# A six-layer decoder on one core: the second half's instructions in another order

## The chip, the cores and the metric

The kernel runs on one core of a Trainium2 chip. The metric is the device time of one execution in microseconds. The kernel before takes 2904.91 us, the median of 3 runs (2900.38 to 2905.92).

## The reference

The input is x, 128 sequences of 64 rows and 128 columns, beside a context of the same shape. Six layers follow, each with its residual sum and a layer norm:

```python
x = _layernorm(x + _L0_attn_ref(x, ...), axis=-1)                 # 16 heads of 64
x = _layernorm(x + _L0_xattn_ref(x, ctx_1024, ctx_1024, ...))     # 16 heads of 8
x = _layernorm(x + _L0_ffn_ref(x, ...))                           # quantised by one maximum over all rows
x = _layernorm(x + _L1_attn_ref(x, ...))                          # latents of 64, causal
x = _layernorm(x + _L1_xattn_ref(ctx_1024, x, mask_BxS2_bf1, ...))
x = _layernorm(x + _L1_ffn_ref(x, ...))                           # 8 experts, 2 chosen
```

In the fifth, queries come from the rows of x ("latents"), keys and values from the normed context rows and the latents together; queries and keys are normed per head of 64 (square, mean, root), and 128 keys are attended by 64 queries in each sequence. In the sixth, all 8 experts are computed and mixed by weights that are zero but for two.

## The kernel before

The rows are cut into 16 groups of 512 (8 sequences). A first half (`pass_a`) does the first two layers of all groups; the maximum that the third layer needs splits the program there. The second half (`pass_b(f, m, n)`) does the other four layers as a software pipeline. One call works on three groups at once: layers three and four of group n, the attention of layer five of group m = n - 1, and the experts of layer six of group f = n - 2. Sixteen calls have an m; fourteen have all three.

There is no scheduler: the order on each engine is the order in which the code issues, the same calls standing once in each engine's program, and semaphores (`Signal`s) carry what one engine hands to another. A wait stops everything behind it on that engine. PSUM is cut into five tiles, which several steps share in turn: pa, pb and pc of two banks, pd and pe of one.

What a call does for m, in TensorE's order: the head-wise query blocks of four row tiles (`queries`, L665, into pc for even and pa for odd tiles) are squared by ScalarE (`query_square`, L1062), summed by VectorE (`query_sum`, L1577, L1578), rooted by ScalarE (L1067, L1068), scaled by VectorE (`scale_q`, L1588), transposed back (`turn_q`, L673), and kept by ScalarE and VectorE (L1072, L1583). Between them stand the eight key projections of the first four sequences (`keys`, L685, into pb), copied by ScalarE (L1085) with squares by ScalarE (L1084, odd p, ahead of its own copy) and GpSimd (`square`, L1332, even p), and the sums of those squares (`key_sums`, L695). The loop index p runs over these eight; c is 0 for the first four sequences and 1 for the last four. Then four sequences follow, i = 1 to 4: values (`values_y`, L712, kept by ScalarE in `keep_v`, L1100), scores (`scores_y`, L732), their scaling by VectorE (`scale_s`, L1606), ScalarE's exponentials (`exps`, L1106), `attend_y` (L745), the division by the sums (`norm_z`, L1614 and L1617), `turn_z` (L756) and ScalarE's copy (`keep_z`, L1112). For c = 1 keys go into pc and the same repeats. The output projection (`project_y`, L764, four row tiles into pa) ends the call, with the first query block of the next group (`queries(n, 0)`) among it; the residual sum x5 (L1751), its statistics and norm follow on VectorE.

What n and f add shares the one bank pe: for n `turn_xn`, `quantised`, `sum_x3`, `turn_x3`, `latents_1`, `values_1`, `scores_1`, `turn_p1`, `attend_1`, `project_1` and `sum_x4`, for f the gate and eight `experts` (L805), each of which VectorE mixes from PSUM (`mix`, L1659 and L1661). ScalarE's copies out of pe for n are `keep` (L1043). A norm is bn_stats (L1524), bn_aggr (L1527), ScalarE's root in two steps (`root`, L1035 and L1036) and four tensor_scalar (L1533). `x3_stat`, `x4_stat` and `x5_stat` are set by the last bn_aggr; `experts(6)` waits for `x4_stat` and `queries(m, 1)` for `x5_stat` before they write the bank that VectorE summed from.

Of the kernel before, what the change touches and what calls it, by code (L numbers as in the profile page):

```python
# [24 lines left out]
ALU = mybir.AluOpType  # L25
# [84 lines left out]
def decoder(nc, x, ctx_t, ctx, mask_t, weights_a, weights_b, weights_ab, be, consts, consts16, out):  # L110
# [5 lines left out]
    with ExitStack() as stack:  # L116
# [132 lines left out]
        def tiled(a, n):  # L249
# [50 lines left out]
            sig("yv_made", SEQ), sig("yv_kept", SEQ), sig("ys_made", SEQ), sig("ys_scaled", SEQ), sig("yp_ready", SEQ, 1),  # L300
            sig("yz_made", SEQ), sig("yz_normed", SEQ), sig("yz_turned", SEQ), sig("yz_kept", SEQ), sig("yo_made"))
        ones_set = sig("ones_set")
        x5_stat, x5_rstd, x5_ready, x5_turned, x5t_ready = (
            sig("x5_stat", 1, 1), sig("x5_rstd"), sig("x5_ready"), sig("x5_turned"), sig("x5t_ready"))
        gate_made, gap_ready, gap_exp, cw_ready, cw_turned, cwt_ready, be_made = (
# [14 lines left out]
        @block.sync  # L320
        def _(sp):

            for ahead in (xb_ready, n_ready, n_turned, stat1, vx_made, r2_ready, peak_done, cn_ready, stored, yp_ready,
                          x5_stat):
                sp.sem_inc(ahead.sem, ahead.lead)
            for dst, src in ((cst[:, :], consts), (cst16[:, :], consts16), (be_sb[:, :], be), (mask8[:, :], mask_t),
                             (wts[:, WIDE:AN], weights_a[:, WIDE:AN]), (wts_ab[:, :], weights_ab),
                             (wts[:, 0:2 * INNER], weights_a[:, 0:2 * INNER])):
                sp.dma_start(dst, src).then_inc(loaded.sem, 16)

            sp.dma_start(wts[:, 2 * INNER:WIDE], weights_a[:, 2 * INNER:WIDE]).then_inc(loaded_late.sem, 16)
            for g in range(G):

                sp.wait_ge(xb_ready.sem, xb_ready.at(g, 0))
                sp.wait_ge(n_ready.sem, n_ready.at(g, 0))
                sp.dma_start(x_in[:, :, :], x_v[g]).then_inc(x_loaded.sem, 16)

                sp.wait_ge(vx_made.sem, vx_made.at(g, 0))
                sp.dma_start(flat(c_in), ctxt_v[g]).then_inc(c_loaded.sem, 16)


            sp.wait_ge(o_made.sem, G)
            sp.dma_start(wts[:, 0:WIDE], weights_b[:, 0:WIDE]).then_inc(loaded.sem, 16)
            sp.wait_ge(peak_done.sem, G + peak_done.lead)
            sp.dma_start(wts[:, WIDE:BN], weights_b[:, WIDE:BN]).then_inc(loaded.sem, 16)


            def load_context(n):
                sp.wait_ge(cn_ready.sem, cn_ready.at(n, 0))
                sp.dma_start(c_in[:, :, :], ctx_v[n]).then_inc(cb_loaded.sem, 16)  # L350

            def store(f):
                sp.wait_ge(x6_ready.sem, x6_ready.at(f, 1))
                sp.dma_start(out_v[f], x6[:, :, :]).then_inc(stored.sem, 16)

            load_context(0)
            load_context(1)
            for g in range(1, G - 1):
                load_context(g + 1)
                store(g - 1)  # L360
            store(G - 2)
            store(G - 1)
            sp.wait_ge(stored.sem, 16 * G + stored.lead)

        @block.tensor
        def _(pe):
# [203 lines left out]
            def pass_b(f, m, n):  # L570
# [84 lines left out]
                def queries(i, t):  # L655
                    dst = (pc, pa)[t % 2]
                    if t == 0:
                        pe.wait_ge(ln_kept.sem, ln_kept.at(i, 1))
                    if t == 1:
                        pe.wait_ge(x5_stat.sem, x5_stat.at(m, 0))  # L660
                    if t >= 2:
                        pe.wait_ge(yq_a.sem, yq_a.at(m, t - 1))
                        pe.wait_ge(yq_v.sem, yq_v.at(m, t - 1))
                    for c in range(2):
                        last = pe.matmul(dst[:, 512 * c:512 * c + 512], tl[:, t * P:(t + 1) * P],  # L665
                                         w("yq", 512 * c, 512 * c + 512), start=True, stop=True)
                    last.then_inc(yq_made.sem, 1)
# [113 lines left out]

                def turn_cw():
                    pe.wait_ge(cw_ready.sem, cw_ready.at(f, 1))
                    bank_free(x3_stat, n)
                    for t in range(TILES):
                        last = pe.transpose(pe_[0:E8, t * P:(t + 1) * P], cw[:, t, :], ident)
                    last.then_inc(cw_turned.sem, 1)
# [20 lines left out]
                for c in range(2):  # L808
                    for p in range(NP + 2):
# [5 lines left out]
                            key_sums(c, p // 9)  # L815
                        if m is not None and c == 0:

                            if p == 1:
                                queries(m, 1)
                                turn_q(0)  # L820
                            if p == 3:
                                turn_q(1)
                                queries(m, 2)
                            if p == 5:
                                queries(m, 3)
                            if p == 6:
                                turn_q(2)
                            if p == 8:
                                turn_q(3)
                        if f is not None and c == 0:  # L830
                            if p == 2:
                                turn_x5()
                            if p == 3:
                                gate()
                        if n is not None and c == 0:
                            if p == 5:
                                turn_xn()
                            if p == 6:
                                quantised()
                        if n is not None and c == 1:  # L840
                            if p == 3:
                                turn_p1()
                            if p == 6:
                                attend_1()
                        if f is not None and c == 1:
                            if p == 5:
# [12 lines left out]
                    if f is not None:  # L859
                        if c == 0:  # L860
                            expert_bias()
                        else:
                            experts(6, x4_stat)
                    for i in range(1, 5):
                        if m is not None and i < 4:
                            values_y(4 * c + i)
# [9 lines left out]
                            if i == 3:  # L876
                                scores_1()
                        if m is not None and c == 1 and i == 4:
                            for t in range(TILES - 1):
                                project_y(t)  # L880
                        if m is not None:
                            attend_y(4 * c + i - 1)
# [12 lines left out]
                    queries(n, 0)  # L895
                if m is not None:
                    turn_z(SEQ - 1)
                    project_y(TILES - 1)

            pass_b(None, None, 0)  # L900
# [7 lines left out]
        def _(act):  # L908
# [121 lines left out]
            def pass_b(f, m, n):  # L1030
# [95 lines left out]
                for c in range(2):  # L1126
                    for p in range(NP + 1):
# [29 lines left out]
                        if n is not None and c == 1:  # L1157
                            if p == 3:
                                keep(p1t, pe_[:, :], p1_turned, p1t_ready)
                            if p == 6:  # L1160
                                keep(z1, pe_[:, :], z1_made, z1_kept, bias=w("bv1"))
                    if m is not None:
                        keep_sums(c)
# [6 lines left out]
                    if m is not None:  # L1170
                        key_root(c)
                        exps(4 * c)
                    if n is not None and c == 1:
                        root_n(ln_stat, ln_rstd)
                    for i in range(1, 5):
                        if m is not None and i < 4:
                            keep_v(4 * c + i)
                        if n is not None and c == 0 and i == 1:
                            keep(tT[:, :], pe_[:, :], x3_turned, x3t_ready)
                        if m is not None and i < 4:  # L1180
                            exps(4 * c + i)
                        if n is not None and c == 0:
                            if i == 1:
                                keep(latt, pe_[0:R, :], lat_made, lat_kept)
                            if i == 2:
                                keep(v1, pe_[:, :], v1_made, v1_kept)
                        if n is not None and c == 1 and i == 4:
                            keep_cn()
                        if m is not None and i >= 2:
# [7 lines left out]
                            keep_ln()  # L1197
                        if f is not None and c == 1 and i == 2:
                            root(f, x6_stat, lnv, mv, rstd, x6_rstd)
                if n is not None:  # L1200
                    query_square(n, 0)
                if m is not None:
                    keep_z(SEQ - 1)
                if n is not None:
                    query_root(n, 0)
                if m is not None:
                    root(m, x5_stat, lnv, mv, rstd, x5_rstd)
# [155 lines left out]
        def _(dve):  # L1363
# [155 lines left out]
            def pass_b(f, m, n):  # L1519
# [23 lines left out]

                def sum_x3():
                    dve.wait_ge(f_made.sem, f_made.at(n, 1))
                    own(dve.scalar_tensor_tensor(flat(res), pe_[:, :], ffs[:, 6:7], flat(x2), ALU.mult, ALU.add))
                    norm_stats(res, statsx, mvx, x3_stat)

                def shift_1():
# [11 lines left out]
                def sum_x4():  # L1561
                    dve.wait_ge(o1_made.sem, o1_made.at(n, 1))
                    dve.wait_ge(x3b_ready.sem, x3b_ready.at(n, 1))
                    own(dve.tensor_tensor(flat(res), pe_[:, :], flat(xb), ALU.add))
                    norm_stats(res, statsx, mvx, x4_stat)

                def make_x4():
# [180 lines left out]
                if m is not None:  # L1748
                    dve.wait_ge(yo_made.sem, yo_made.at(m, 1))
                    dve.wait_ge(x4b_ready.sem, x4b_ready.at(m, 1))  # L1750
                    own(dve.tensor_tensor(flat(resx), pa[:, 0:512], flat(xbx), ALU.add))  # L1751
                    norm_stats(resx, stats, mv, x5_stat)
                if n is not None:
                    scale_q(n, 0)
# [96 lines left out]
```

## Time and profile before

| what | us |
|---|---|
| median of 3 runs | 2904.91 |
| profiled execution | 2897.81 |
| its span | 2895.7 |
| TensorE busy | 2502.5 (86%) |
| VectorE busy | 1808.0 (62%) |
| ScalarE busy | 1344.2 (46%) |
| GpSimd busy | 585.9 (20%) |

The span is the time from the first to the last instruction of the profiled execution. TensorE's busy time has modelled ends, since matmuls overlap; a start is firmer than an end. Times in the timeline rows below are us from the span's start, and all of them are taken around one call of the second half, from 2014 to 2122 us, which repeats in the calls beside it.

### The profile page before, as it was taken

The page shows a single profiled execution, that of the slowest core. Times are in us where ns is not written, and L with a number is a line of the kernel's source. Part 1 is how long each engine was busy: PE and PEld are TensorE (multiplying, and loading weights), DVE is VectorE, ACT ScalarE, POOL GpSimd, SP SyncE. Part 2 cuts the span into 40 slices and gives each one's busy share as a digit, 9 for nine tenths or more (in the row PEclk, how much of TensorE's full clock was granted, in tenths as well). Part 3 has the DMA queues.
Part 4 walks back from the last instruction along what each step waited for, and adds up shares of the span by engine and source line. Part 5 has one row for each costly group of instructions (what it writes and reads, how often), then busy time and mean ns, then how long its engine had stood idle before and what let it go on. Part 6 is the DMA issues. An engine that isn't in the chain of part 4 may idle for free.

```text
span 2895.7 us, 74340 instructions
## 1 busy us (share of the span) xinstructions
PE 2502.5 (86%) x32496; PEld 1580.5 (55%) x32496; DVE 1808.0 (62%) x4229; ACT 1344.2 (46%) x2339; POOL 585.9 (20%) x583
## 2 busy tenths in 40 slices
PE   6989998899988873699899989989989999998995
PEld 3655565566665552365555655555555565555553
DVE  3676667776666662446666666665666666666554
ACT  2444444444444431355544555544545455555451
POOL 1132222222222321221121121121112112112010
PEclk9999999999999985699999999999999999999996
DMA  1000000000000000000000000000000000000000
GB/s 67 9 9 13 9 10 9 9 9 9 9 13 9 9 31 15 4 6 2 9 9 2 9 9 6 4 9 9 1 9 9 2 9 9 2 9 9 6 1 8
DMA packets 29218, 28.22 MB, mean 10 GB/s; under 512 B 1240, under 2 KB 26080, under 8 KB 28512
## 3 DMA queue, kind: packets, MB, share of 16 engines
q1 hardware_dynamic: 28896, 23.47, 2.7%
q8 instruction: 257, 4.21, 0.6%
q14 instruction: 65, 0.53, 0.1%
HBM read 19.27 MB, written 4.19 MB: 8 GB/s over the span
## 4 chain that ended last, share of the span: by engine, by line
PE 55%; DVE 27%; ACT 13%; issue 3%; POOL 0%; DMA 0%; SPq 0%; DVEq 0%; POOLq 0%; ACTq 0%
PE pa L712 5%; PE pa L764 4%; PE pe L805 4%; PE pc L732 3%; PE pa L428 3%; PE pc L685 3%; PE pb L745 3%; PE pc L417 3%; PE pc L447 3%; PE pa L411 3%; PE pb L501 2%; DVE small L1524 2%; DVE st L1588 2%; DVE small L1577 2%; PE pc L665 2%
## 5 line engine op out<-in xcount | busy, mean ns | idle before, releaser
L1332 POOL TENSOR_TENSOR sq<-kt 128x512 f32<-128x512 f32 x128 | 133.2, 1041 | 712.5 <-ACT kt L1085 565.3
L712 PE MATMUL pa<-wts,vblk 128*128 128x512 f32 x512 | 247.2, 605 | 22.5 <-ACT va L1100 22.5
L1252 POOL TENSOR_TENSOR va<-va,small 128x1024 f32<-128x1024 f32 x64 | 121.7, 1902 | 641.6 <-DVE small L1415 641.6
L1606 DVE TENSOR_TENSOR st<-pc,small 128x1024 f32<-128x1024 f32 x128 | 156.2, 1221 | 101.6 <-PE pc L732 87.8
L1661 DVE SCALAR_TENSOR_TENSOR y<-pe,small,y 128x128 f32<-128x128 f32 x448 | 157.1, 351 | 92.6 <-PE pe L805 79.0
L1106 ACT ACTIVATE st<-st,small 128x1024 f32<-128x1024 f32 x128 | 146.8, 1147 | 122.8 <-DVE st L1606 122.8
L805 PE MATMUL pe<-wts,tx 128*128 128x512 f32 x256 | 149.4, 667 | 44.4 <-ACT kq L1043 21.7
L712 PEld LDWEIGHTS pa<-wts,vblk 128*128 128x128 f32 x512 | 90.6, 189 | 146.3 <-issue 96.7
L1100 ACT ACTIVATE va<-pa 128x1024 f32<-128x1024 f32 x128 | 130.2, 1017 | 84.8 <-PE pa L712 84.6
L732 PEld LDWEIGHTS pc<-qt,kt 64*64 64x64 f32 x8192 | 131.1, 134 | 70.3 <-issue 57.9
L938 ACT ACTIVATE st<-st 128x1024 f32<-128x1024 f32 x64 | 67.6, 1057 | 217.0 <-DVE st L1407 217.0
L1035 ACT ACTIVATE small<-small,cst 128x4 f32<-128x4 f32 x96 | 28.5, 297 | 290.9 <-DVE small L1527 290.9
L411 PE MATMUL pa<-tT,wts 128*128 128x512 f32 x256 | 136.4, 614 | 26.7 <-ACT qt L933 18.5
L1395 DVE TENSOR_SCALAR kt<-pc,wts 128x512 f32<-128x512 f32 x128 | 94.4, 747 | 103.7 <-PE pc L417 103.7
L745 PE MATMUL pb<-va,st 128*64 128x65 f32 x4096 | 151.6, 225 | 0.8 <-DVE sq L1617 0.8
L428 PE MATMUL pa<-wts,tT 128*128 128x512 f32 x256 | 126.7, 618 | 28.5 <-ACT zt L942 28.5
L745 PEld LDWEIGHTS pb<-va,st 128*64 128x64 f32 x4096 | 133.8, 137 | 28.7 <-issue 18.7
L732 PE MATMUL pc<-qt,kt 64*64 64x64 f32 x8192 | 148.6, 221 | 0.9 <-DVE st L1606 0.9
L764 PE MATMUL pa<-wts,zt 128*128 128x128 f32 x1024 | 121.2, 277 | 18.2 <-ACT zt L1112 18.2
L417 PE MATMUL pc<-tT,wts 128*128 128x512 f32 x256 | 133.1, 601 | 2.5 <-DVE kt L1395 2.5
L685 PE MATMUL pc<-vblk,wts 128*128 128x512 f32 x256 | 129.5, 606 | 5.4 <-ACT kt L1085 5.4
L1112 ACT ACTIVATE zt<-pd 128x512 f32<-128x512 f32 x128 | 75.5, 590 | 124.2 <-PE pd L756 124.2
(232 smaller groups left out, 5413.3 us busy)
## 6 DMA issues: line engine op xcount, KB each, us to landing
x_in<-x SPq DMA_DIRECT2D x16, 256.0 KB, 2.8
c_in<-ctx_t SPq DMA_DIRECT2D x16, 256.0 KB, 2.7
c_in<-ctx SPq DMA_DIRECT2D x16, 256.0 KB, 3.1
out<-zx SPq DMA_DIRECT2D x16, 256.0 KB, 2.4
wts<-weights_a SPq DMA_DIRECT2D x2, 1024.0 KB, 9.2
wts<-weights_b SPq DMA_DIRECT2D x1, 2048.0 KB
wts<-weights_a SPq DMA_DIRECT2D x1, 969.0 KB
wts<-weights_b SPq DMA_DIRECT2D x1, 807.5 KB
```

Of the source, the lines that this page charges most:

```text
L411: pe.matmul(pa[:, 512 * (p % 2):512 * (p % 2) + 512], w("q0", P * p, P * p + P), tT[:, :], start=True, stop=True).then_inc(q_made.sem, 1)
L417: pe.matmul(pc[:, 512 * (p % 2):512 * (p % 2) + 512], w("k0", P * p, P * p + P), tT[:, :], start=True, stop=True).then_inc(k_made.sem, 1)
L428: last = pe.matmul(pa[:, 512 * c:512 * c + 512], tT[:, t * P:(t + 1) * P], w("v0", 512 * c, 512 * c + 512), start=True, stop=True)
L685: pe.matmul((pb, pc)[c][:, 512 * (p % 2):512 * (p % 2) + 512], w("yk", P * p, P * p + P), kvt[:, 4 * c:4 * c + 4, :], start=True, stop=Tru ...
L712: last = pe.matmul(pa[:, 512 * h:512 * h + 512], kvt[:, b, :], w("yv", 512 * h, 512 * h + 512), start=True, stop=True)
L732: last = pe.matmul(pc[S * half:S * half + S, col:col + S], kt[r, p, keys_at:keys_at + S], qt[r, p, S * b:S * b + S], start=True, stop=True)
L745: last = pe.matmul(pb[S * e:S * e + S, at:at + DH + 1], pr[:, NP * e + p, :], vy[:, b % 2, 2 * p + e, :], start=True, stop=True)
L764: last = pe.matmul(pa[:, t * P:t * P + P], zt[:, p, t * P:t * P + P], w("yo", P * p, P * p + P), start=(p == 0), stop=(p == NP - 1))
L805: pe.matmul(pe_[:, :], tx[:, t * P:(t + 1) * P], w("exp", 512 * c, 512 * c + 512), start=True, stop=True).then_inc(e_made.sem, 1)
L1106: act.activation(st[:, b % 2, :], st[:, b % 2, :], ACT.Exp, bias=mbl[:, b:b + 1]).then_inc(yp_ready.sem, 1)
L1606: dve.tensor_tensor(st[:, b % 2, :].rearrange("p (e a n) -> p e a n", e=2, n=S), pc[:, :].rearrange("p (e a n) -> p e a n", e=2, n=S), by_ ...
L1661: last = dve.scalar_tensor_tensor(y[:, t, :], made, weight, y[:, t, :], ALU.mult, ALU.add)
```

## The change

No computation changes. Three signals are new: `x3_summed`, `x4_summed` and `x5_summed` are set by the residual sum itself, and TensorE waits for them where it waited for the statistics (`turn_cw`, `experts(6)`, `queries(m, 1)`). On TensorE `queries(m, 1)` moves ahead of the second key projection, `queries(m, 3)` ahead of the sixth key projection and the key sums, `attend_1` behind the eighth key projection of c = 1, and the third tile of `project_y` from the first group of projections to the last. On ScalarE the root for layer five's latents (`root_n(ln_stat, ...)`) moves behind `keep_v(5)`, the copies of latents and values of layer four move ahead of the exponentials of the same i, the copy after `attend_1` follows it behind p = 7, and `query_square(n, 0)` goes behind `keep_z(7)`.

```diff
@@ tensor: queries, turn_cw
                     if t == 1:
-                        pe.wait_ge(x5_stat.sem, x5_stat.at(m, 0))
+                        pe.wait_ge(x5_summed.sem, x5_summed.at(m, 0))
...
-                    bank_free(x3_stat, n)
+                    bank_free(x3_summed, n)
...
                         if m is not None and c == 0:
 
+                            if p == 0:
+                                queries(m, 1)
                             if p == 1:
-                                queries(m, 1)
                                 turn_q(0)
                             if p == 3:
                                 turn_q(1)
                                 queries(m, 2)
-                            if p == 5:
-                                queries(m, 3)
-                            if p == 6:
-                                turn_q(2)
-                            if p == 8:
-                                turn_q(3)
                         if f is not None and c == 0:
                             if p == 2:
                                 turn_x5()
                             if p == 3:
                                 gate()
+                        if m is not None and c == 0:
+                            if p == 4:
+                                queries(m, 3)
+                            if p == 6:
+                                turn_q(2)
+                            if p == 7:
+                                turn_q(3)
...
-                            if p == 6:
+                            if p == 7:
                                 attend_1()
...
-                            experts(6, x4_stat)
+                            experts(6, x4_summed)
...
-                            for t in range(TILES - 1):
+                            for t in range(TILES - 2):
                                 project_y(t)
...
                     turn_z(SEQ - 1)
+                    project_y(TILES - 2)
                     project_y(TILES - 1)
@@ scalar
-                            if p == 6:
+                            if p == 7:
                                 keep(z1, pe_[:, :], z1_made, z1_kept, bias=w("bv1"))
...
                         exps(4 * c)
-                    if n is not None and c == 1:
-                        root_n(ln_stat, ln_rstd)
                     for i in range(1, 5):
                         if m is not None and i < 4:
                             keep_v(4 * c + i)
+                        if n is not None and c == 1 and i == 1:
+                            root_n(ln_stat, ln_rstd)
                         if n is not None and c == 0 and i == 1:
                             keep(tT[:, :], pe_[:, :], x3_turned, x3t_ready)
-                        if m is not None and i < 4:
-                            exps(4 * c + i)
                         if n is not None and c == 0:
                             if i == 1:
                                 keep(latt, pe_[0:R, :], lat_made, lat_kept)
                             if i == 2:
                                 keep(v1, pe_[:, :], v1_made, v1_kept)
+                        if m is not None and i < 4:
+                            exps(4 * c + i)
...
-                if n is not None:
-                    query_square(n, 0)
                 if m is not None:
                     keep_z(SEQ - 1)
                 if n is not None:
+                    query_square(n, 0)
                     query_root(n, 0)
@@ vector: sum_x4; sum_x3 and the sum of x5 alike
-                    own(dve.tensor_tensor(flat(res), pe_[:, :], flat(xb), ALU.add))
+                    dve.tensor_tensor(flat(res), pe_[:, :], flat(xb), ALU.add).then_inc(x4_summed.sem, 1)
+                    dve.wait_ge(x4_summed.sem, x4_summed.at(n, 1))
                     norm_stats(res, statsx, mvx, x4_stat)
```

On TensorE, at the end of a call and the start of the next, before (24 rows of L764 are three tiles of `project_y`, L685 the key projections, L665 the query blocks, L756 `turn_z`, L673 `turn_q(0)`):

```order
L764 MATMUL pa<-wts,zt 128x128 x24
L745 MATMUL pb<-va,st 64x65 x16
L756 MATMUL pd<-cst,sq 128x128 x4
L665 MATMUL pc<-wts,kq 128x512 x2
L756 MATMUL pd<-cst,sq 128x128 x4
L764 MATMUL pa<-wts,zt 128x128 x8
L685 MATMUL pb<-vblk,wts 128x512 x2
L665 MATMUL pa<-wts,kq 128x512 x2
L673 MATMUL pc<-cst,st 128x128 x8
```

The same place of the changed kernel, whose lines have moved down by one:

```order
L765 MATMUL pa<-wts,zt 128x128 x16
L746 MATMUL pb<-va,st 64x65 x16
L757 MATMUL pd<-cst,sq 128x128 x4
L666 MATMUL pc<-wts,kq 128x512 x2
L757 MATMUL pd<-cst,sq 128x128 x4
L765 MATMUL pa<-wts,zt 128x128 x16
L686 MATMUL pb<-vblk,wts 128x512
L666 MATMUL pa<-wts,kq 128x512 x2
L686 MATMUL pb<-vblk,wts 128x512
L674 MATMUL pc<-cst,st 128x128 x8
```

The third tile's projection now stands behind the last `turn_z`, and the second query block between the first two key projections.

On ScalarE, at i = 1 and 2 of c = 0, before (L1100 is `keep_v`, L1106 `exps`, L1043 the copies for n: tT, then latents, then values; L1035 and L1036 the root for the context's norm):

```order
L1100 ACTIVATE va<-pa 128x16x64
L1043 ACTIVATE tT<-pe 128x512
L1106 ACTIVATE st<-st,small 128x1024
L1043 ACTIVATE kq<-pe 64x512
L1035 ACTIVATE small<-small,cst 128x4
L1036 ACTIVATE small<-small 128x4
L1100 ACTIVATE va<-pa 128x16x64
L1106 ACTIVATE st<-st,small 128x1024
L1043 ACTIVATE kq<-pe 128x512
```

In the changed kernel (L1104 is `keep_v`, L1110 `exps`, L1047 the copies, L1039 and L1040 the root):

```order
L1104 ACTIVATE va<-pa 128x16x64
L1047 ACTIVATE tT<-pe 128x512
L1047 ACTIVATE kq<-pe 64x512
L1110 ACTIVATE st<-st,small 128x1024
L1039 ACTIVATE small<-small,cst 128x4
L1040 ACTIVATE small<-small 128x4
L1104 ACTIVATE va<-pa 128x16x64
L1047 ACTIVATE kq<-pe 128x512
L1110 ACTIVATE st<-st,small 128x1024
```

Each of the two copies has changed places with the exponential ahead of it.

On ScalarE, at the start of the four sequences of c = 1, before (the first row is `exps(4)`, L1035 and L1036 the root of `ln_stat`):

```order
L1106 ACTIVATE st<-st,small 128x1024
L1035 ACTIVATE small<-small,cst 128x4
L1036 ACTIVATE small<-small 128x4
L1100 ACTIVATE va<-pa 128x16x64
L1106 ACTIVATE st<-st,small 128x1024
```

And in the changed kernel:

```order
L1110 ACTIVATE st<-st,small 128x1024
L1104 ACTIVATE va<-pa 128x16x64
L1039 ACTIVATE small<-small,cst 128x4
L1040 ACTIVATE small<-small 128x4
L1110 ACTIVATE st<-st,small 128x1024
```

`keep_v(5)` now stands ahead of the two steps of the root.

## Rows read from the trace of the kernel before

**Rows 1.** The page's chain that ended last, by engine.

```profile
PE 55%; DVE 27%; ACT 13%; issue 3%; POOL 0%; DMA 0%; SPq 0%; DVEq 0%; POOLq 0%; ACTq 0%
```

**Rows 2.** The second half by windows: stretch, length, busy per engine, granted clock, DMA.

```profile
1400.00:2700.00 1300.00, 1181.95 (x13947) 725.35 (x13949) 837.73 (x2295) 654.42 (x1169) 222.67 (x247) 1.00 0.02 6
```

**Rows 3.** Waits of TensorE, second half: waiting line, releaser: total us, times, longest.

```profile
PE pa L673 <- DVE st L1588: 40.0, 32, 2.0
PE pa L712 <- ACT va L1100: 22.5, 15, 1.5
PE pe L805 <- ACT kq L1043: 21.7, 28, 1.0
PE pa L764 <- ACT zt L1112: 18.2, 16, 1.2
PE pe L632 <- DVE y L1661: 11.7, 14, 0.8
PE pe L805 <- DVE small L1527: 10.1, 14, 0.7
```

**Rows 4.** Timeline, end of a call: start, us, engine, line, operation [idle before, releaser].

```profile
2014.18 5.52 PE L764 MATMUL pa<-wts,zt 128*128 128x128 f32 x48
...
2024.70 2.05 PE L764 MATMUL pa<-wts,zt 128*128 128x128 f32 x16 [1.16 <-ACT zt L1112]
...
2024.05 0.59 ACT L1112 ACTIVATE zt<-pd 128x512 f32<-128x512 f32 x1
```

**Rows 5.** Timeline, start of the next call, TensorE, ScalarE and VectorE.

```profile
2026.59 1.88 PE L685 MATMUL pb<-vblk,wts 128*128 128x512 f32 x4
2028.85 1.98 PE L665 MATMUL pa<-wts,kq 128*128 128x512 f32 x4 [0.38 <-DVE small L1527]
...
2035.20 1.10 PE L673 MATMUL pa<-cst,st 128*128 128x128 f32 x8 [1.33 <-DVE st L1588]
...
2029.75 0.59 ACT L1084 ACTIVATE sq<-pb 128x512 f32<-128x512 f32 x1
...
2030.87 1.03 ACT L1062 ACTIVATE va<-pa 128x1024 f32<-128x1024 f32 x1
...
2026.79 0.69 DVE L1751 TENSOR_TENSOR resx<-pa,xbx 128x512 f32<-128x512 f32 x1 [1.17 <-PE pa L764]
...
2031.93 1.22 DVE L1577 TENSOR_REDUCE small<-va 128x16 f32<-128x1024 f32 x1
```

**Rows 6.** Timeline, third and fourth query block: GpSimd, VectorE, ScalarE.

```profile
2041.73 1.04 POOL L1332 TENSOR_TENSOR sq<-kt 128x512 f32<-128x512 f32 x1 [6.27 <-PE pd L695]
...
2045.61 1.04 POOL L1332 TENSOR_TENSOR sq<-kt 128x512 f32<-128x512 f32 x1 [2.84 <-ACT kt L1085]
...
2041.75 1.04 DVE L1631 TENSOR_TENSOR small<-small 128x4 f32<-128x4 f32 x1
...
2045.49 1.21 DVE L1577 TENSOR_REDUCE small<-va 128x16 f32<-128x1024 f32 x1
...
2043.89 1.03 ACT L1062 ACTIVATE va<-pa 128x1024 f32<-128x1024 f32 x1
```

**Rows 7.** Source view, L1578 over the whole span: ns minimum/median/maximum, first and last start.

```profile
L1578 DVE TENSOR_SCALAR small<-small x64: 174/174/410, 1207.1 to 2774.0; 128x16 f32<-128x16 f32 x64
```

**Rows 8.** Timeline, four sequences of c = 1, to the next projections.

```profile
2107.16 1.01 ACT L1100 ACTIVATE va<-pa 128x1024 f32<-128x1024 f32 x1
...
2101.57 1.22 DVE L1606 TENSOR_TENSOR st<-pc,small 128x1024 f32<-128x1024 f32 x1 [0.86 <-ACT small L1094]
...
2108.97 0.69 DVE L1617 TENSOR_TENSOR sq<-pb,small 128x512 f32<-128x512 f32 x1
2109.57 1.50 DVE L1661 SCALAR_TENSOR_TENSOR y<-pe,small,y 128x128 f32<-128x128 f32 x4
...
2111.22 1.15 PE L745 MATMUL pb<-va,st 128*64 128x65 f32 x32
...
2118.15 4.07 PE L764 MATMUL pa<-wts,zt 128*128 128x128 f32 x35
```

More of the change, by code:

```diff
@@ L302, in decoder @@
         ones_set = sig("ones_set")
+        x3_summed, x4_summed, x5_summed = sig("x3_summed"), sig("x4_summed"), sig("x5_summed", 1, 1)
         x5_stat, x5_rstd, x5_ready, x5_turned, x5t_ready = (
@@ L323, in _ @@
             for ahead in (xb_ready, n_ready, n_turned, stat1, vx_made, r2_ready, peak_done, cn_ready, stored, yp_ready,
-                          x5_stat):
+                          x5_stat, x5_summed):
                 sp.sem_inc(ahead.sem, ahead.lead)
@@ L1545, in sum_x3 @@
                     dve.wait_ge(f_made.sem, f_made.at(n, 1))
-                    own(dve.scalar_tensor_tensor(flat(res), pe_[:, :], ffs[:, 6:7], flat(x2), ALU.mult, ALU.add))
+                    dve.scalar_tensor_tensor(flat(res), pe_[:, :], ffs[:, 6:7], flat(x2), ALU.mult,
+                                             ALU.add).then_inc(x3_summed.sem, 1)
+                    dve.wait_ge(x3_summed.sem, x3_summed.at(n, 1))
                     norm_stats(res, statsx, mvx, x3_stat)
@@ L1750, in pass_b @@
                     dve.wait_ge(x4b_ready.sem, x4b_ready.at(m, 1))
-                    own(dve.tensor_tensor(flat(resx), pa[:, 0:512], flat(xbx), ALU.add))
+                    dve.tensor_tensor(flat(resx), pa[:, 0:512], flat(xbx), ALU.add).then_inc(x5_summed.sem, 1)
+                    dve.wait_ge(x5_summed.sem, x5_summed.at(m, 1))
                     norm_stats(resx, stats, mv, x5_stat)
```

## Prediction

> **What bounds the kernel now.** I read the chain that ended last first [rows 1]: TensorE holds 55% of the span, VectorE 27%, ScalarE 13%; DMA has no share, so the order of three engines' work is the question. All edits lie in the second half. In a stretch from its middle [rows 2] TensorE is busy for 1181.95 of 1300 us at a granted clock of 1.00, which is 2.4 GHz, VectorE for 837.73, ScalarE for 654.42: TensorE is nearest to full, and it gains only where it waits. Its waits come next [rows 3]. Six of them hold 124 us between them, and each stands beside an edit. Last I read the timeline of one call. The block of projections at its end starts at 2014.18 and again at 2118.15 [rows 4, 8], so a call takes 104 us, and a wait that goes in each call is worth 14 to 16 times itself.
>
> **End of the call (A).** The fourth tile's projection (L764) starts at 2024.70 after 1.16 us of nothing, released by ScalarE's copy L1112, which itself starts only at 2024.05, behind the square of the next query block [rows 4]. Now the copy comes ahead of the square, and the third tile's projection, a third of 5.52 us or 1.84, stands between the transposition and the fourth tile. The copy takes 0.59, so 1.84 covers it. The same work is issued, hence A takes away the whole wait: 18.2 us in 16 calls [rows 3]. The price is the square, 0.6 us later. Its sum and root on VectorE and ScalarE (1.22 us, then three small steps) end before the residual sum x5 needs VectorE, with about half a microsecond to spare; if that cover were gone, half of A would be. `attend_y(7)` comes 1.8 us sooner, and its exponential was ready when the projections began.
>
> **Start of the next call (B).** `queries(m, 1)` waits for the sum L1751 (2026.79 + 0.69 = 2027.5) and no more for the statistics, so it starts at 2027.5 and not at 2028.85 [rows 5]; its wait of 0.38 us goes. But TensorE is not what ends last here. `turn_q(1)` at 2035.20 waits for VectorE (L1588), and VectorE has been working without a break since the residual sum [rows 5]. What TensorE gains in this stretch it waits longer at 2035.20: nothing won. And something is lost. ScalarE's order is unchanged: both copies of the first two key projections, with a square, then the square of the query block. The second key projection now stands behind the query block: 2027.5 + 1.98 + half of 1.88 = 2030.4. Then come ScalarE's square (0.59) and copy, about 0.95 together since they overlap, and the query square starts at about 2031.4 instead of 2030.87. It ended at 2031.90 and VectorE's sum L1577 began at 2031.93 [rows 5], so there is no slack, and the VectorE chain to 2035.20 comes 0.5 us later. Bounds: 0.4, if the blocks run without any gap, and 0.95, all of ScalarE's two steps. I take 0.5, worked out from the rows of this very place: 15 x 0.5 = 7.5 us lost.
>
> **The fourth query block and the key sums (C).** `queries(m, 3)` goes ahead of the sixth key projection and the key sums, which come some 1.85 us later (1.98 less the overlap). Two things wait for the key sums: ScalarE's square of the sixth key tile, behind which the square of the fourth query block is queued, and two GpSimd squares. In the trace GpSimd's square starts at 2041.73, released by L695 [rows 6]; it will start near 2043.6. ScalarE then does the key square and copy (0.95) and the query square (1.03): ready near 2045.5. Before, it ended at 2044.92, and VectorE took it up at 2045.49 [rows 6]: a slack of 0.57 is used up, and VectorE starts at the same time. So bringing the query block forward wins nothing. The last GpSimd square comes behind ScalarE's next key copy and moves from 2045.61 [rows 6] to about 2046.1, where it runs to 2047.1. VectorE's sum ends at 2045.49 + 1.21 = 2046.7, and L1578 follows. At 2041.75 L1631, a step on 4 columns, took 1.04 us and ended with GpSimd's square (2041.73 + 1.04) [rows 6], where L1578 on 16 columns takes 0.174 [rows 7]: VectorE was stopped by it. So L1578 is stopped from 2046.7 to 2047.1, 0.38 us. The stop of L1631 goes, 0.87 us, but VectorE then waits for the query square all the same. Bounds: a gain of 0.87, if that wait were not there; a loss of 1.85 - 0.57 + 0.38 = 1.7, if the whole delay got through. By its own longest case, 0.410 [rows 7], L1578 would lose 0.24; I take 0.38, by the nearer row at 2041.75: 15 x 0.38 = 5.7 us lost.
>
> The Trainium skill ("SBUF — State Buffer", section "Who interferes with whom") speaks against this edit: a tensor_scalar in a two-port mode and GpSimd exclude each other for a whole instruction, and so, against a GpSimd read, does a tensor_tensor with both inputs in SBUF, while a tensor_reduce never contends. The stop of L1631 agrees, and so does L1577, which takes 1.21 beside GpSimd's square at 2045.61 as it does at 2031.93. By the rule the sum holds 5.7 us for C, by L1578's longest case 3.6.
>
> **Copies ahead of exponentials (D).** `experts(0)` and `experts(1)` wait for ScalarE's copies of latents and values (L1043), 21.7 us in 28 waits, at most 1.0 [rows 3]: in each the copy stood behind an exponential of 1.15. Now it stands ahead. The exponential loses at most one copy (0.6), and `attend_y`, for which it is made, comes 5 us later. Nothing else is queued there that TensorE needs sooner. All of it goes: 21.7 us, 1.55 in each of 14 calls, since VectorE's mixes here follow TensorE and have idle time ahead of them.
>
> **`attend_1` behind the eighth key projection (E).** It waits for a mix (L632, 11.7 us in 14) [rows 3]; one key projection (0.94) now fills the 0.84. But the copy that `experts(5)` needs stands behind the eighth key's square and copy on ScalarE, and TensorE has nothing between `attend_1` and `experts(5)` any more: the gap moves behind `attend_1`. Bounds: 0.84 gained, 1.0 lost (that copy's length and its two neighbours' less what runs meanwhile). The rows are of one size, so nothing.
>
> **Start of the four sequences of c = 1 (F).** `experts(6)` waits for the statistics of x4 (10.1 us in 14 calls, 0.72 each), and `values_y(6)` for `keep_v(5)` (L1100, 22.5 in 15, 1.50 each) [rows 3], which started at 2107.16 behind the root of the latents' statistics [rows 8]. Both go, 2.2 us. What is late next is VectorE: from `scale_s(4)` at 2101.57 to the end of the last mix at 2109.57 + 1.50 it has no gap, and its order is unchanged. `scores_y(5)` can't be before 2102.8, and `attend_y(5)` waits for `norm_z(4)`, which ends at 2108.97 + 0.69 = 2109.66. So `attend_y(5)` moves from 2111.22 to 2109.72: 1.50 and not 2.2 [rows 8]. Behind that VectorE's own gaps of about 1.2 us close, and TensorE keeps its 1.5 to the projections at 2118.15. 15 x 1.5 = 22.5 us. Bounds: nothing, if VectorE holds the rest back, and 32.6, the two waits whole.
>
> `x3_summed` is worth nothing: the transposition behind `turn_cw` waits for a ScalarE copy that stands behind the root of the same statistics. SP's and POOL's queues keep their order, and the loads lie far from their users.
>
> **The sum.** A 18.2, D 21.7, F 22.5 gained, B 7.5 and C 5.7 lost: 49.2 us. Against the profiled execution (2897.81) that gives 2848.6; this execution was 7.1 us under the median of the runs, so for the median 2904.91 - 49.2 = 2855.7, say 2856.
>
> **The rivals.**
>
> 1. B and C cost nothing, since a call's front has slack that one timeline does not show: 62.4 gained, 2842.5. For it: L1631's stop really goes. Against it: the query square of B ended 0.03 us before its use.
> 2. F is taken back: VectorE's block from 2101.57 on decides the call's end, as 9.5 us without a gap suggest [rows 8]; then 26.7 remain, 2878. Against it are the gaps that follow that block.
> 3. D and F are both taken back at the next wait for VectorE: A less B and C is 5.0, 2900, no change that can be told. The edit then does not do what it says.
> 4. The other side: TensorE is not the bound at all; its waits mirror one loop through VectorE and ScalarE from the residual sum to the next one, and A, D and F only move waits, while B and C lengthen that loop by 0.88 in 15 calls: 13.2 lost, 2918. It decides once TensorE's next waits take back more than 3.3 of the 4.2 us per call. For it: the largest wait, L673 on VectorE with 40.0, stays [rows 3], and VectorE and ScalarE hold 40% of the chain [rows 1]. Against it: VectorE is busy for 64% of the stretch, TensorE for 91% [rows 2].
>
> **Chances.** The forecast 0.56, rival 1 0.13, rival 2 0.18, rival 3 0.08, rival 4 0.05. Low end: A, D and F whole with B + C at -0.47 per call (0.4 lost, 0.87 gained) is 69 us, 2836. High end: B and C at 0.95 + 1.7 leave 23 us, 2882; rival 2 is inside. The range 2836 to 2881 holds the first three cases but for their tails, a little over 0.8. A measurement of this kernel can tell about 0.2%, 5.8 us, from no change: faster 0.87, same 0.08, slower 0.05.
>
> **What the changed profile would show.** A: no wait of L764's successor on L1112. B: the idle time of `turn_q(1)` grows from 1.33 to more than 2 us, and ScalarE's query square starts after the second key copy. C: L1578 of the fourth block near 0.5 us, L1631 near 0.17, `turn_q(3)` still waiting for VectorE. D: `experts(0)` and `experts(1)` without a wait for L1043's successor. E: a wait of `experts(5)` instead of `attend_1`. F: `values_y(6)` without a wait, a new one of `attend_y(5)` for `norm_z`. A call should take about 100.7 us instead of 104. It is wrong if calls are shorter by less than 1 us, or if the front grows by over 2.

## The result and the profile after

| | before | after |
|---|---|---|
| median, us | 2902.64 (2899.05 to 2905.92, 4 runs) | 2857.2 (2856.36 to 2861.5, 4 runs) |
| span of the profiled execution | 2895.7 | 2855.2 |

The ratio is 0.9847, with a 95% interval of 0.983 to 0.9864: 45 us less, where 49 were forecast. That the sum came so near is in part luck: its parts together gave some 9 us more than forecast, and a term of some 15 us that the forecast did not have stood against them.

First the chain that ended last, by engine, which answers to [rows 1]. VectorE's share fell from 27% to 21%, TensorE's rose from 55% to 63%.

```profile
PE 63%; DVE 21%; ACT 13%; issue 3%; POOL 0%; DMA 0%; SPq 0%; DVEq 0%; ACTq 0%; POOLq 0%
```

TensorE's waits in the second half, against [rows 3] (waiting line, releaser, total us, times, longest; lines are one to six further down):

```profile
PE pa L674 <- DVE st L1594: 61.4, 32, 2.9
PE pe L806 <- ACT kq L1047: 12.2, 14, 0.9
PE pb L746 <- DVE sq L1623: 11.5, 15, 0.8
```

The waits of A, D and F (L764, L805 twice, L712) are gone. L806 waits now for the copy after `attend_1`, which is E: 11.7 us of `attend_1` became 12.2 of `experts(5)`. L746 for `norm_z` is the new wait that F named. And `turn_q`, L674, waits 61.4 us instead of 40.0.

The starts of the residual sum x5 on VectorE mark a call's length:

```profile
1903.67 0.69 DVE L1757 TENSOR_TENSOR resx<-pa,xbx 128x512 f32<-128x512 f32 x1 [0.60 <-PE pa L765]
...
2003.74 0.69 DVE L1757 TENSOR_TENSOR resx<-pa,xbx 128x512 f32<-128x512 f32 x1 [0.60 <-PE pa L765]
...
2105.50 0.69 DVE L1757 TENSOR_TENSOR resx<-pa,xbx 128x512 f32<-128x512 f32 x1 [0.60 <-PE pa L765]
```

One call takes 100.07 us and the next 101.76; before, all took 103.97 to 103.99. Of the 14 full calls between two such starts, five take about 100.1 us, the first, fourth, seventh, tenth and thirteenth, and nine take 101.8 to 102.1. TensorE's timeline at the start of a short call and of a long one shows where the two part:

```profile
1912.60 1.09 PE L674 MATMUL pa<-cst,st 128*128 128x128 f32 x8 [2.21 <-DVE st L1594]
1913.53 1.88 PE L666 MATMUL pc<-wts,kq 128*128 128x512 f32 x4
...
2012.67 1.43 PE L674 MATMUL pa<-cst,st 128*128 128x128 f32 x8 [2.21 <-DVE st L1594]
2013.89 3.27 PE L666 MATMUL pc<-wts,kq 128*128 128x512 f32 x4
2017.01 0.95 PE L779 MATMUL pe<-wts,tx 128*128 128x8 f32 x8
```

After the same idle time of 2.21 us, the third query block takes 1.88 us in one call and 3.27 in the other. The windows of the two (stretch, length, busy time of five engines, granted clock, DMA) give the reason:

```profile
1913.50:1916.90 3.40, 3.40 (x16) 2.07 (x15) 1.15 (x2) 1.71 (x2) 0.00 (x0) 1.00 0.00 0
2013.90:2017.30 3.40, 3.40 (x9) 1.61 (x8) 0.75 (x1) 0.78 (x2) 0.00 (x0) 0.59 0.00 0
```

The granted clock is 1.00 (2.4 GHz) in the first and on average 0.59 in the second, most of it at the lower level, 1.2 GHz. Such a short fall of the clock is called a drop from here on. In the calls of the kernel before, where TensorE stood idle for 1.33 us at this place [rows 5], no drop is recorded; the same window reads

```profile
2035.20:2038.60 3.40, 3.40 (x20) 2.44 (x20) 0.75 (x1) 1.84 (x4) 0.26 (x1) 1.00 0.00 0
```

The Trainium skill ("TensorE: Matmul & The Clock Gate", section "HAM oscillation — how this bites in real kernels") says that a TensorE which idles long enough between bursts is throttled again and starts the next burst cold. The rows agree that what follows the idle time runs slow, in nine of fourteen calls; but the Trainium skill wants an idle stretch longer than the 2.21 us here, and there the measurement decides.

### The profile page after: what moved, and what is told of

Same layout as the page of the kernel before. It is cut to its first block, busy times and chain, and to the rows that moved or that the text cites. A ratio compares the mean times of both kernels' runs of the same rounds, so it can differ in the third digit from the quotient of the medians.

```text
span 2855.2 us, 74341 instructions
## 1 busy us (share of the span) xinstructions
PE 2505.5 (88%) x32496; PEld 1591.9 (56%) x32496; DVE 1800.8 (63%) x4229; ACT 1343.2 (47%) x2339; POOL 586.2 (21%) x583
## 4 chain that ended last, share of the span: by engine, by line
PE 63%; DVE 21%; ACT 13%; issue 3%; POOL 0%; DMA 0%; SPq 0%; DVEq 0%; ACTq 0%; POOLq 0%
PE pa L713 5%; PE pb L746 4%; PE pa L765 4%; PE pe L806 4%; PE pc L686 4%; PE pa L429 3%; PE pc L418 3%; PE pc L448 3%; PE pc L733 3%; PE pa L412 3%; PE pb L502 2%; PE pc L666 2%; PE pd L757 2%; PE pa L666 2%; DVE small L1407 2%
## 5 line engine op out<-in xcount | busy, mean ns | idle before, releaser
L1110 ACT ACTIVATE st<-st,small 128x1024 f32<-128x1024 f32 x128 | 146.7, 1146 | 117.9 <-DVE st L1612 117.9
L806 PE MATMUL pe<-wts,tx 128*128 128x512 f32 x256 | 149.2, 666 | 24.7 <-ACT kq L1047 12.2
L746 PE MATMUL pb<-va,st 128*64 128x65 f32 x4096 | 151.6, 225 | 11.9 <-DVE sq L1623 11.5
L1104 ACT ACTIVATE va<-pa 128x1024 f32<-128x1024 f32 x128 | 129.9, 1014 | 59.8 <-PE pa L713 59.7
L746 PEld LDWEIGHTS pb<-va,st 128*64 128x64 f32 x4096 | 134.2, 137 | 41.3 <-issue 18.9
L1583 DVE TENSOR_REDUCE small<-va 128x16 f32<-128x1024 f32 x64 | 78.1, 1220 | 118.5 <-ACT va L1066 118.5
L1039 ACT ACTIVATE small<-small,cst 128x4 f32<-128x4 f32 x96 | 28.5, 297 | 255.5 <-DVE small L1530 255.5
L686 PE MATMUL pb<-vblk,wts 128*128 128x512 f32 x256 | 132.1, 598 | 0.0
```

The costliest lines, as they stand in the source:

```text
L686: pe.matmul((pb, pc)[c][:, 512 * (p % 2):512 * (p % 2) + 512], w("yk", P * p, P * p + P), kvt[:, 4 * c:4 * c + 4, :], start=True, stop=Tru ...
L746: last = pe.matmul(pb[S * e:S * e + S, at:at + DH + 1], pr[:, NP * e + p, :], vy[:, b % 2, 2 * p + e, :], start=True, stop=True)
L806: pe.matmul(pe_[:, :], tx[:, t * P:(t + 1) * P], w("exp", 512 * c, 512 * c + 512), start=True, stop=True).then_inc(e_made.sem, 1)
L1110: act.activation(st[:, b % 2, :], st[:, b % 2, :], ACT.Exp, bias=mbl[:, b:b + 1]).then_inc(yp_ready.sem, 1)
```

## The experiments

The first runs ask whether the idle time makes the drops, the later ones what each part of the change is worth. Theory 1: the forecast's mechanisms hold, and the longer idle time ahead of `turn_q(1)`, which B makes, costs clock, 1.7 us in each call that it hits. Rival 1: the drops come from TensorE's higher load. Rival 2: VectorE decides and the drops cost nothing. Times are medians of 5 executions, of 4 for B alone; ratios are to the kernel before, with the 95% interval.

**Filling the idle time.**

```diff
                             if p == 3:
+                                for _ in range(2):
+                                    pe.matmul(pd[:, :], w("yk", 0, P), kvt[:, 0:4, :], start=True, stop=True)
                                 turn_q(1)
```

> The changed kernel with two more matrix products (the size of a key projection each, 0.86 us) written to bank pd and read by nobody, on TensorE just ahead of turn_q(1), where it stands idle for 2.21 us. Theory 1 (that idle time drops the granted clock to 0.5 for 3.4 us in 10 of the calls, 1.7 us each): the products fit into the idle time, the drops go, every call takes 100.1 us, 2857 - 17 = 2840. Rival 1 (the drops come from TensorE's higher load, 93.5% instead of 91%, not from the idle time): drops stay or grow with two products more, 2857 or above. Rival 2 (VectorE's chain is what decides and the drops cost nothing): 2857.

2844.05 us, ratio 0.9788 (0.9773 to 0.9804). The two products stand in the gap, and the query block behind has its 1.88 us:

```profile
2005.86 1.88 PE L825 MATMUL pd<-vblk,wts 128*128 128x512 f32 x4
2008.23 1.09 PE L674 MATMUL pa<-cst,st 128*128 128x128 f32 x8 [0.49 <-DVE st L1596]
2009.16 1.88 PE L666 MATMUL pc<-wts,kq 128*128 128x512 f32 x4
```

Thirteen of the calls take 100.05 to 100.17 us and one 100.39; the windows of 1300 to 2600 us, of the changed kernel and of this one, read:

```profile
1300.00:2600.00 1300.00, 1215.46 (x14431) 752.21 (x14430) 852.71 (x2360) 672.68 (x1199) 227.34 (x253) 0.99 0.02 7
```

```profile
1300.00:2600.00 1300.00, 1237.85 (x14597) 767.41 (x14596) 858.79 (x2376) 678.56 (x1209) 234.01 (x260) 1.00 0.03 7
```

More work on TensorE (1237.85 us busy, not 1215.46), a full clock, and 13 us less in the median, 15.4 by the 14 calls. Both rivals fall: idle time, not load, brought the drops, and they cost time.

**The order on ScalarE.**

```diff
-                            if p == 1:
-                                query_square(m, 1)
+                            if p == 0:
+                                query_square(m, 1)
+                            if p == 1:
                                 keep_q(0)
```

> The changed kernel with ScalarE's square of the second query block put ahead of the second key tile's square and copy. Theory 1: VectorE's chain from the residual sum to turn_q(1) goes from 8.93 back to 8.42 us, 0.51 in 14 or 15 calls, 7 us; TensorE's idle time there goes from 2.21 to 1.70 us; if that is short enough for the clock, the 17 us of the drops go too: 2833; if not, 2850. Rival (the loss of 0.51 has another cause than the order on ScalarE): 2857.

2831.16 us, ratio 0.9757 (0.9742 to 0.9772): 13 us under the filled kernel, which still had B's 0.5 us. Calls take 99.46 us, without a drop, 0.60 less than the filled kernel's, which is 8 of the 13 us; the chain from the residual sum to `turn_q(1)` takes 8.33 us, and the idle time is now

```profile
2000.51 1.09 PE L674 MATMUL pa<-cst,st 128*128 128x128 f32 x8 [1.60 <-DVE st L1595]
2001.44 1.88 PE L666 MATMUL pc<-wts,kq 128*128 128x512 f32 x4
```

1.60 us, and the clock holds. So the 0.5 us of B came from the key tile's square and copy ahead of the query square.

**The second query block at its old place.** The kernel after with `queries(m, 1)` moved:

```diff
-                            if p == 0:
-                                queries(m, 1)
                             if p == 1:
+                                queries(m, 1)
                                 turn_q(0)
```

> The changed kernel with queries(m, 1) back behind the second key projection; it still waits for the sum alone. Theory 1: the chain to turn_q(1) is 8.42 us again, idle time 1.7 us in one piece, 2833 without clock drops, 2850 with them, the same as with the square first. Rival (the earlier query block was worth something of itself): slower than the kernel with the square first by up to 0.9 us a call, 13 us.

2830.97 us, ratio 0.9751 (0.9737 to 0.9764), calls of 99.48 us and a chain of 8.34 us: the same as with the square first. The earlier block has no worth of its own.

**The key sums between `attend_1` and `experts(5)`.**

```diff
-                        if m is not None and p in (5, 9):
-                            key_sums(c, p // 9)
+                        if m is not None and p in (5, 9 - c):
+                            key_sums(c, int(p > 5))
```

> The changed kernel with the second key sums of c = 1 (1.0 us) put between attend_1 and experts(5), where TensorE now waits 0.87 us for ScalarE's copy. Theory 1 (the wait moved there from ahead of attend_1 and can be filled): project_1 comes 0.9 us sooner in 14 calls, 12 us: 2845, clock drops unchanged at about 10. Rival (VectorE's mix of experts(5), on which project_1 waits, takes its place): 2857, with a wait of project_1 for the mix.

2839.21 us, ratio 0.9773 (0.9757 to 0.9789). Calls without a drop take 99.24 us, 0.83 less, since the sums fill the wait:

```profile
2065.92 1.13 PE L633 MATMUL pe<-stx,kq 128*128 128x128 f32 x8
2066.98 1.07 PE L696 MATMUL pd<-sq,cst 128*32 128x512 f32 x8
2067.97 1.13 PE L806 MATMUL pe<-wts,tx 128*128 128x512 f32 x2
```

No wait for the mix follows. Against the expectation, only three of the 14 calls were hit by a drop, although the idle time ahead of `turn_q(1)` is as long as before (L674 waits 61.5 us in all): 18 us gained, not 12. The length of the idle time alone does not say in which call the clock falls. That every third call was spared in the changed kernel suggests that the moment at which the idle time comes plays a part; no run tests this, and it stays open.

**Each part alone, on the kernel before.** A is `project_y` and the copy ahead of the square, D the two copies ahead of the exponentials, F `x4_summed` and the later root, B the second query block with `x5_summed`, each as in the diff of the change; here in short form.

```diff
# A                                        # B
-for t in range(TILES - 1):                -x5_stat -> +x5_summed in queries(m, 1)
+for t in range(TILES - 2):                +if p == 0: queries(m, 1)
# D                                        # F
-exps(4 * c + i) ahead of latt and v1      -experts(6, x4_stat)
+exps(4 * c + i) behind them               +experts(6, x4_summed); root_n behind keep_v(5)
```

> The kernel before with part A alone: the third tile of project_y behind the last turn_z, and ScalarE's copy ahead of the square. By the forecast the wait of 1.16 us goes in 16 calls, 18.2 us: 2884.5, ratio 0.9937. The trace of the whole change showed 1.44 us a call less in this stretch, 21.6 us: 2881, 0.9926. Rival (the block's gain is taken back by the VectorE chain at the start of the next call): 2903.

> The kernel before with part D alone: ScalarE's copies of latents and values ahead of the exponentials. Forecast 21.7 us: 2881, ratio 0.9925; by the stretch in the trace of the whole change 1.83 us a call, 25.6 us: 2877, 0.991. Rival (a later wait on VectorE's mixes takes it back): 2903.

> The kernel before with part F alone: experts(6) waits for the sum of x4, and the root of the latents' statistics goes behind keep_v(5). Forecast 22.5 us, since VectorE's chain leaves 1.5 of the 2.2 us a call: 2880, ratio 0.9923; by the stretch of the whole change 1.40 us a call, 20 us: 2883. Rival 1 (both waits whole): 32.6 us, 2870. Rival 2 (taken back by VectorE): 2903.

> The kernel before with part B alone: the second query block ahead of the second key projection, released by the sum. Forecast a loss of 0.5 us in 15 calls, 7.5 us: 2910, ratio 1.0026. With the clock term that the forecast did not hold (idle time of 2.2 us ahead of turn_q(1), 1.7 us in up to 10 calls) up to 24 us: 2927, 1.008, with drops to a granted clock of 0.5 in the records. Rival (the earlier block is harmless): 2903.

| part | us | ratio (95%) | a call, us (103.98 before) |
|---|---|---|---|
| A | 2874.56 | 0.9921 (0.9907 to 0.9934) | 102.54 |
| D | 2873.75 | 0.992 (0.9906 to 0.9934) | 102.15 |
| F | 2877.33 | 0.9925 (0.9912 to 0.9939) | 102.56 |
| B | 2925.65 | 1.0091 (1.0076 to 1.0106) | 104.49, and 106.1 to 106.2 in 10 of 14 |

By the ratios A, D and F gain 22.9, 23.2 and 21.7 us alone. Together they make a call 1.44 + 1.83 + 1.42 = 4.69 us shorter; with the 0.51 of B and the 0.25 of C taken off that is 3.93, and a call of the changed kernel without a drop is 3.91 shorter, so each part gives its own again in the whole. In F the two waits are gone, and 11.5 us of the new one stand in their place, as in the whole change:

```profile
PE pb L746 <- DVE sq L1619: 11.5, 15, 0.8
```

B alone makes the kernel 26 us slower. Its calls without a drop are 0.51 longer, and the rest is the clock: in the stretch behind one `turn_q(1)`

```profile
2051.96 1.97 PE L674 MATMUL pa<-cst,st 128*128 128x128 f32 x8 [2.21 <-DVE st L1590]
2053.72 2.67 PE L666 MATMUL pc<-wts,kq 128*128 128x512 f32 x4
```

```profile
2051.90:2055.30 3.40, 3.34 (x10) 2.44 (x11) 0.76 (x2) 1.35 (x3) 0.32 (x1) 0.50 0.00 0
```

the granted clock is 0.50 throughout. So the edit that the forecast priced at 7.5 us cost more than three times as much. TensorE is busy for 1177.33 us of the window from 1300 to 2600 us, where the kernel before has 1182.82, so its load is no higher here, which speaks against rival 1 once more.

**C undone, where no drop blurs it.** On the kernel with the square first:

```diff
+                            if p == 5:
+                                queries(m, 3)
...
-                            if p == 4:
-                                queries(m, 3)
```

> The kernel with the square first (2831, 99.46 us a call, no clock drops), with queries(m, 3) put back behind the key sums: part C undone where no clock drop blurs it. Forecast for C: 0.38 us a call lost, so 99.1 us a call and 2826; by the trace of the whole change 0.25 (L1584 takes 0.41 and not 0.17, and the key sums come late), 99.2 and 2828. Rival (the earlier block is worth something): 100 us a call, 2838.

2828.34 us, ratio 0.9745 (0.9731 to 0.976), not to be told from 0.9757 by time; but each call takes 99.20 us instead of 99.46, so C costs 0.26. VectorE in this kernel has the long step of L1631 back, and the short L1578 (lines L1638 and L1585 here):

```profile
2004.74 1.04 DVE L1638 TENSOR_TENSOR small<-small 128x4 f32<-128x4 f32 x1
...
2009.73 0.17 DVE L1585 TENSOR_SCALAR small<-small 128x16 f32<-128x16 f32 x1
```

**The mends together.** `best` is the changed kernel with the square first and the key sums between; `best_c` has C undone as well.

```diff
+                            if p == 0:
+                                query_square(m, 1)
...
+                        if m is not None and p in (5, 9 - c):
+                            key_sums(c, int(p > 5))
```

> The changed kernel with both mends that gained alone: the square first on ScalarE and the second key sums between attend_1 and experts(5). If they add: 99.46 - 0.83 = 98.6 us a call without clock drops, 2831 - 12 = 2819, ratio 0.971. Rival (the idle time ahead of turn_q(1) lands on the clock again, as 3 of 14 calls did with the sums between): 1.7 us a call where it does.

> The same with part C undone as well: 98.6 - 0.25 = 98.35 us a call, 2815, ratio 0.970; rival as in the kernel without C: no gain or a loss of up to 7 us.

2819.26 us, ratio 0.9718 (0.9704 to 0.9731), and 2817.21 us, ratio 0.9702 (0.9689 to 0.9716). Calls take 98.64 and 98.38 us, and no drop falls into a full call in either, with an idle time of 1.60 us ahead of `turn_q(1)`. Both are faster than the kernel before and the changed one (0.9847); the two can't be told apart by time.

## Why the prediction was right, and where it was not

**A** (18.2 us forecast) gave 1.44 us a call and 22.9 alone; **D** (21.7) gave 1.83 a call and 23.2 alone. Both mechanisms are as written. The size was taken from idle times, and was too small by 0.28 us a call in A (1.44 against 1.16) and by as much in D's two waits together (1.83 against 1.55). Idle times start at modelled ends of matmuls, which is the likely reason. In A the starts bear it out in part: the last `turn_z` and `project_y` start 1.77 us apart before (2022.93 and 2024.70) and 0.43 after (1999.53 and 1999.96), which is 1.34 and not 1.16; the rest is not shown. One small reading of the forecast is off and changes nothing here: the exponential for `attend_y(7)` ends at 2014.72, half a microsecond behind the first projection and not ahead of it.

**B**: the chain from the residual sum to `turn_q(1)` was forecast 0.5 us longer; it was 8.93 us instead of 8.42. The idle time of `turn_q(1)` was forecast to grow to more than 2 us, and grew to 2.21. The step that failed is the sentence that what TensorE gains there it waits longer, "nothing won": the longer wait has a price of its own. [Rows 2] showed a clock of 1.00 for the old waits and nothing for longer ones, and the forecast carried that 1.00 over to a wait that it had itself made longer. The same trace held the price in its first half, outside the rows that the forecast read: there TensorE stands idle for 2.60 us ahead of L501 in 15 groups, and behind seven of them the clock falls to its lower level, while it stays up behind the up to 1.7 us that the same groups have ahead of L428. One of the seven:

```profile
238.15 1.47 PE L501 MATMUL pb<-cst,stx 128*128 128x128 f32 x8 [2.60 <-ACT stx L970]
```

```profile
238.50:241.90 3.40, 3.40 (x65) 2.50 (x67) 0.99 (x1) 1.02 (x1) 1.90 (x1) 0.53 0.00 0
```

The term that was missing is 1.7 us in nine calls, 15 us. One more drop, in the last and shorter call, is not B's: it follows 2.88 us of idle time ahead of `turn_q(3)`, and the filled kernel has it at the same place. In the nine calls the forecast's own sign of being wrong, a front that grows by over 2 us, was met: from the residual sum to `turn_q(3)` it is 24.42 us in such a call (2003.74 to 2028.16), 21.97 before (2026.79 to 2048.76); over all 14 calls the front grew by 1.85 on average. After, and before:

```profile
2028.16 1.09 PE L674 MATMUL pa<-cst,st 128*128 128x128 f32 x8 [1.60 <-DVE st L1594]
```

```profile
2048.76 1.09 PE L673 MATMUL pa<-cst,st 128*128 128x128 f32 x8 [1.10 <-DVE st L1588]
```

**C** was forecast at 0.38 us and cost 0.25: from `turn_q(1)` to `turn_q(3)` it is 13.81 us in calls without a drop, 13.56 before, and 13.55 with C undone. VectorE shows both halves of the mechanism:

```profile
2020.91 0.17 DVE L1637 TENSOR_TENSOR small<-small 128x4 f32<-128x4 f32 x1
...
2024.65 1.22 DVE L1583 TENSOR_REDUCE small<-va 128x16 f32<-128x1024 f32 x1 [0.32 <-ACT va L1066]
2025.91 0.41 DVE L1584 TENSOR_SCALAR small<-small 128x16 f32<-128x16 f32 x1
```

and GpSimd's square beside the last of them:

```profile
2025.25 1.04 POOL L1335 TENSOR_TENSOR sq<-kt 128x512 f32<-128x512 f32 x1 [1.61 <-ACT kt L1089]
```

L1631 (here L1637) is short, the sum waits for the query square, and L1578 (here L1584) takes 0.41 and ends at 2026.32, 0.03 behind GpSimd's square. Its own 0.17 us are within the 0.41, so 0.24 was lost, the price that its longest case gave [rows 7] and that the forecast put aside for 0.38. The rule that a tensor_scalar in a two-port mode is stopped until GpSimd's instruction ends (the Trainium skill, "SBUF — State Buffer", section "Who interferes with whom") agrees with these rows; that this tensor_scalar runs in such a mode is not shown.

**E** at nothing was right: from the first key projection of c = 1 to `project_1` it is 16.51 us in both traces (2080.86 to 2097.37, and 2058.44 to 2074.95); the wait merely changed place. **F** was forecast at 1.50 us and gave 1.40 in the whole and 1.42 alone, 21.7 us; the limit by `norm_z`, which made it 1.5 and not 2.2, stands as a new wait. A call without a drop is 3.91 us shorter, with 0.76 lost at its front as against 0.88 in the forecast.

Of the forecast's rivals, 1, 2 and 3 are out: B and C were not free, and D and F were not taken back. Rival 4 was right that lengthening VectorE's front costs, and wrong that A, D and F only move waits. None held the clock.

So 2856 was met by two errors of opposite sign. A call was forecast at 100.7 us; without drops it takes 100.1, with them 101.2 on average. The filled kernel, without drops in its full calls, is 59 us under the kernel before, where the forecast had 49 and the changed kernel has 45. In the traces 14 calls at 3.91 us are 55 us, and the nine drops leave 39; the stretch ahead of them, shorter by 2.8, and the last call, longer by 1.8, bring this near the 40.5 between the two spans. The medians lie 5 us further apart, since the profiled execution of before was that much under its median.

## What to carry to other kernels

Where two engines alternate, a producer brought forward on one engine can be a loss if the queue of the engine that takes it is not reordered with it. Here ScalarE's order turned an earlier query block into a loss, and one moved line made the kernel 26 us faster; even then the earlier block won nothing (99.46 us a call, and 99.48 with the block at its old place). An idle stretch of TensorE that grows is a term of the sum even off the critical path, since the clock can fall behind it; look at the granted clock call by call, since an average of 0.99 hid 15 us. Look in the trace of before, too, for the longest idle stretches anywhere in the program and the clock behind them: here its first half had the answer. Of a wait that can't be shortened, ask which independent work could stand in it: the key sums did for 0.83 us a call.

## What was not expected of the hardware

Idle stretches of 1.60 us ahead of `turn_q(1)` in an otherwise busy call left the clock at 1.00 in all 14 calls, stretches of 2.21 us brought 1.2 GHz in 9 or 10 of 14 in two kernels and in 3 of 14 in a third. In the slow stretch a query block took 2.6 to 3.6 us instead of 1.88. Two products that nobody reads, 1.88 us of work, saved 13 us in the median.
